# The last block of a fused ViT layer: three of the four hidden fills start before the expert is chosen, and ScalarE drains the block ahead

## What was changed

In the last block only, `hid0`, `hid1` and `hid2` are begun ahead: new fills `pre0` and `pre1` behind the logits, and `pre2` behind `fin@14`, issue the `w1` product with start=True and stop=False into the place of the `hid` fill; the mask is added behind it with stop=True once `onehot_t` is there. `hid3` stays whole, mask first. The places of block 15 change: `hid0` in 7, `hid1` in 8, `hid2` in 9, `hid3` in 7 behind `hid0`, `o2` in 8 behind `hid1`. The drain of `fin@14` becomes a ScalarE copy of 128x512 values into `conv1`, which frees `both`; VectorE does ReLU, residual and `out_sb` from that copy in a new entry `out@14`, behind its drains of the four `hid` fills, and the store of block 14 waits for it.

```diff
--- before.py
+++ after.py
@@ -64,13 +64,15 @@
 
 
 
-NONE = ("sum", "ln", "pow", "aw", "z")
+NONE = ("sum", "ln", "pow", "aw", "z", "pre", "out")
 
 CHOSEN_BY_DMA = range(3, BLOCKS - 2)
 USUAL, FIRST_TAP, TAP_PLACES = 0, 1, 6
 
 AT_THE_END = {f"{name}@{BLOCKS - 2}": k for name, k in (("hid0", 7), ("hid1", 8), ("hid2", 7), ("hid3", 8), ("o2", 9))}
-AT_THE_END |= {f"{name}@{BLOCKS - 1}": k for name, k in (("hid1", 7), ("hid2", 8), ("o2", 9))}
+AT_THE_END |= {f"{name}@{BLOCKS - 1}": k for name, k in (("hid0", 7), ("hid1", 8), ("hid2", 9), ("hid3", 7), ("o2", 8))}
+
+AHEAD = tuple(f"hid{f}@{BLOCKS - 1}" for f in range(FT - 1))
 PLACES = 10
 WARM_UP = 8
 CHUNK = 3
@@ -166,9 +168,9 @@
 def last_groups():
 
     m = BLOCKS - 1
-    return merged({-1: at(m, "z"), 2: at(m, "pz"), 3: at(m - 1, "hid0 hid1 hid2 hid3 o2"), 5: at(m, "yt"), 6: at(m, "lg"),
-                   7: at(m - 1, "fin"), 8: at(m, "ot"), 9: at(m, "hid0 hid1 hid2 hid3"), 15: at(m, "o2"),
-                   16: at(m, "fin")})
+    return merged({-1: at(m, "z"), 2: at(m, "pz"), 3: at(m - 1, "hid0 hid1 hid2 hid3 o2"), 5: at(m, "yt"),
+                   6: at(m, "lg pre0 pre1"), 7: [*at(m - 1, "fin"), *at(m, "pre2")], 8: at(m, "ot"),
+                   9: at(m, "hid0 hid1 hid2 hid3"), 10: at(m - 1, "out"), 15: at(m, "o2"), 16: at(m, "fin")})
 
 
 def whole_plan():
@@ -309,7 +311,7 @@
         filters_loaded = [sem(f"filters_loaded{k}") for k in range(SLOTS)]
         filters_used = [sem(f"filters_used{k}") for k in range(SLOTS)]
         xn_ready, upper_hidden = sem("xn_ready"), sem("upper_hidden")
-        lower_copied = sem("lower_copied")
+        lower_copied, out_ready = sem("lower_copied"), sem("out_ready")
         choices_stored, choices_loaded = sem("choices_stored"), sem("choices_loaded")
         y_ready, onehot_ready = sem("y_ready"), sem("onehot_ready")
         out_stored = [sem("out_stored0"), sem("out_stored1")]
@@ -362,7 +364,10 @@
 
             def store_block(m):
                 fin = f"fin@{m}"
-                sp.wait_ge(drained[places.of[fin]], places.nth[fin])
+                if m == BLOCKS - 2:
+                    sp.wait_ge(out_ready, 1)
+                else:
+                    sp.wait_ge(drained[places.of[fin]], places.nth[fin])
                 for half in range(HH):
                     rows = out.rearrange("b (c h q t) w -> b q h c (t w)", c=C, h=HH, q=NQ)
                     sp.dma_start(rows[m // NQ, m % NQ, half, :, :],
@@ -583,6 +588,21 @@
                                             ident[rows_of(h), rows_of(h)], start=True, stop=True)
                 return last
 
+            def from_both(to, weights, tokens, f, start, stop):
+
+                for r in range(2):
+                    for c in range(2):
+                        cols = slice(f * 128 + 64 * c, f * 128 + 64 * c + 64)
+                        last = T.matmul(to[rows_of(c), r, :], weights[rows_of(r), cols], tokens[rows_of(r), :],
+                                        start=start, stop=stop)
+                return last
+
+            def begin_hidden(full):
+                name, i = split(full)
+                wait_free(full)
+                wait_drained(f"yt@{i}")
+                from_both(place[places.of[full]], w1, y_t, int(name[3:]), start=True, stop=False)
+
             def fill(full):
                 name, i = split(full)
                 if name.startswith("pow"):
@@ -591,6 +611,8 @@
                     wait_drained("tap5@0")
                     T.matmul(z_ps[:, 1, 0:128], wqk[:, 0, :], wqk[:, 1, :], start=True,
                              stop=True).then_inc(a_written, 1)
+                elif name.startswith("pre"):
+                    begin_hidden(f"hid{name[3:]}@{i}")
                 if name.startswith(NONE):
                     return
                 wait_free(full)
@@ -680,18 +702,16 @@
                     wait_drained(f"ot@{i}")
                     if i == BLOCKS - 1 and f == FT - 1:
                         pe.wait_ge(upper_hidden, 1)
-                    cols = [slice(f * 128 + 64 * c, f * 128 + 64 * c + 64) for c in range(2)]
-                    for r in range(2):
-                        for c in range(2):
-                            if i not in CHOSEN_BY_DMA:
-                                T.matmul(mine[rows_of(c), r, :], mask_w[rows_of(r), cols[c]], onehot_t[rows_of(r), :],
-                                         start=True, stop=False)
-                    for r in range(2):
-                        for c in range(2):
-                            last = T.matmul(mine[rows_of(c), r, :], w1[rows_of(r), cols[c]], y_t[rows_of(r), :],
-                                            start=i in CHOSEN_BY_DMA, stop=True)
+                    ahead = full in AHEAD
+                    if i not in CHOSEN_BY_DMA:
+                        last = from_both(mine, mask_w, onehot_t, f, start=not ahead, stop=ahead)
+                    if not ahead:
+                        last = from_both(mine, w1, y_t, f, start=i in CHOSEN_BY_DMA, stop=True)
                     last.then_inc(done, 1)
                 elif name == "o2":
+                    if i == BLOCKS - 1:
+
+                        pe.wait_ge(upper_hidden, 2)
 
                     for part in range(2):
                         for r in range(2):
@@ -900,6 +920,10 @@
                 elif name == "aw":
                     act.wait_ge(a_written, 1)
                     A.copy(a_w[:, :], z_ps[:, 1, 0:128]).then_inc(a_ready, 1)
+                if full == f"fin@{BLOCKS - 2}":
+                    k = places.of[full]
+                    act.wait_ge(filled[k], places.nth[full])
+                    A.copy(conv1[:, :, 0:256], both[:, :, 0:256]).then_inc(drained[k], 1)
                 if name == "o2" and i >= BLOCKS - 2:
                     k = places.of[full]
                     act.wait_ge(filled[k], places.nth[full])
@@ -1148,6 +1172,16 @@
                     V.tensor_copy(z_sb[:, :], z_ps[:, 0, :])
                     settle()
                     V.tensor_tensor(z_sb[:, :], z_sb[:, :], z_ps[:, 1, :], ALU.add).then_inc(z_copied, 1)
+
+            def put_out(i, experts):
+
+                if i > 1:
+                    dve.wait_ge(out_stored[i % 2], 32 * (i // 2))
+                for r in range(2):
+                    by_half = [t[:, i % 2].rearrange("p (j r) w -> p j r w", r=2)[:, :, r] for t in (out_sb, h2)]
+                    last = V.scalar_tensor_tensor(by_half[0], experts[:, r].rearrange("p (j w) -> p j w", w=D), 0.0,
+                                                  by_half[1], ALU.max, ALU.add)
+                return last
 
             def drain(full):
                 name, i = split(full)
@@ -1185,7 +1219,12 @@
                     dve.wait_ge(filled[k], places.nth[full])
                     V.tensor_scalar(hidden[:, f, 1, :], place[k][:, 1, :], 0.0, None, ALU.max).then_inc(upper_hidden, 1)
                     return
-                if not name.startswith(MINE):
+                if name == "out":
+                    fin = f"fin@{i}"
+                    dve.wait_ge(drained[places.of[fin]], places.nth[fin])
+                    put_out(i, conv1[:, :, 0:256]).then_inc(out_ready, 1)
+                    return
+                if not name.startswith(MINE) or full == f"fin@{BLOCKS - 2}":
                     return
                 k = places.of[full]
                 mine, done = place[k], drained[k]
@@ -1219,13 +1258,7 @@
                         dve.wait_ge(lower_copied, i - (BLOCKS - 3))
                     V.tensor_tensor(o2_sb[:, :], o2_sb[:, :], mine[:, 1, :], ALU.add).then_inc(done, 1)
                 else:
-                    if i > 1:
-                        dve.wait_ge(out_stored[i % 2], 32 * (i // 2))
-                    for r in range(2):
-                        by_half = [t[:, i % 2].rearrange("p (j r) w -> p j r w", r=2)[:, :, r] for t in (out_sb, h2)]
-                        last = V.scalar_tensor_tensor(by_half[0], both[:, r, 0:256].rearrange("p (j w) -> p j w", w=D),
-                                                      0.0, by_half[1], ALU.max, ALU.add)
-                    last.then_inc(done, 1)
+                    put_out(i, both[:, :, 0:256]).then_inc(done, 1)
 
             def find_max(b):
                 def tile(r):
```

## What the kernel has to compute

```python
def reference(x, ...):
    h = _L0_tok_ref(x, conv1_w, ...)                  # dynamic 3x3 filter per pixel; (4, 4096, 64)
    h = h + _L0_attn_ref(_layernorm(h), Wq, bq, Wk, bk, Wv, bv)      # one head over the 4096 rows of an image
    h = h + _L0_ffn_ref(_layernorm(h), router_w, router_b, W1, b1, W2, b2)
    return h

def _L0_ffn_ref(x, router_w, router_b, W1, b1, W2, b2):   # 32 experts, 64 -> 16 -> 64, fp32
    xf = x.reshape(-1, D)
    logits = xf @ router_w.T + router_b
    idx = jnp.argmax(logits, axis=-1)
    h = jnp.einsum('nd,ndh->nh', xf, jnp.take(W1, idx, axis=0)) + jnp.take(b1, idx, axis=0)
    h = jax.nn.relu(h)
    out = jnp.einsum('nh,nhd->nd', h, jnp.take(W2, idx, axis=0)) + jnp.take(b2, idx, axis=0)
    return jax.nn.relu(out).reshape(x.shape)
```

## Baseline

| | before |
|---|---|
| median of 3 runs (lowest to highest) | 1124.98 us (1122.31 to 1128.04) |
| profiled execution, its time | 1123.26 us |
| profiled execution, span of the trace | 1121.5 us |
| TensorE matmul busy | 1089.0 us (97%) |
| VectorE busy | 528.6 us (47%) |
| ScalarE busy | 583.9 us (52%) |
| mean granted TensorE clock | 0.981 |

### One profiled run, no edit

How to read it: one execution, slowest core, us unless ns; L and a number is a source line. 1 busy time by engine, 2 the same in 40 slices (tenths; PEclk the granted TensorE clock), 3 DMA queues, 4 the chain that set the end, 5 groups by cost and what they waited for, 6 DMA issues and landing times.

```text
span 1121.5 us, 28714 instructions
## 1 busy us (share of the span) xinstructions
PE 1089.0 (97%) x12476; PEld 525.2 (47%) x12476; DVE 528.6 (47%) x1039; ACT 583.9 (52%) x656; POOL 14.8 (1%) x48
## 2 busy tenths in 40 slices
PE   7699999999999999999999999999999999999996
PEld 3233333445444454545444455555555555555543
DVE  6687756427055463635647364563423131402313
ACT  2356666555555464545546455454645455454552
POOL 4010000000000000000000000000000000000000
PEclk7799999999999999999999999999999999999998
DMA  6645612112035130332313123240100101010000
GB/s 154 146 109 132 151 42 58 38 41 65 13 71 117 39 96 15 69 77 67 81 40 84 24 68 79 52 94 11 45 7 12 40 11 41 11 42 11 2 1 20
DMA packets 22385, 63.87 MB, mean 57 GB/s; under 512 B 3550, under 2 KB 7454, under 8 KB 21868
## 3 DMA queue, kind: packets, MB, share of 16 engines
q1 hardware_dynamic: 22172, 61.77, 23.0%
q10 hardware_dynamic: 80, 0.16, 0.0%
HBM read 53.31 MB, written 5.47 MB: 52 GB/s over the span
## 4 chain that ended last, share of the span: by engine, by line
PE 95%; DMA 2%; DVE 1%; ACT 1%; issue 1%; SPq 0%; DVEq 0%
PE z_ps L735 39%; PE scores L724 38%; PE both L691 5%; PE both L706 4%; PE both L582 2%; DMA filter_ring<-filters 1%; PE both L714 1%; PE both L630 1%; PE both L620 1%; DMA xin<-x_dram 1%; PE both L651 1%; PE both L670 1%; PE both L661 1%; PE z_ps L706 1%; PE scores L691 0%
## 5 line engine op out<-in xcount | busy, mean ns | idle before, releaser
L955 ACT ACTIVATE probs<-scores 128x1024 f32<-128x1024 f32 x504 | 488.7, 1021 | 457.7 <-PE scores L724 457.7
L724 PE MATMUL scores<-g_t,keys_t 64*64 64x512 f32 x4096 | 511.1, 593 | 3.0 <-ACT g_t L934 1.2
L735 PE MATMUL z_ps<-probs,keys 64*64 64x512 f32 x4096 | 505.5, 590 | 0.0
L724 PEld LDWEIGHTS scores<-g_t,keys_t 64*64 64x64 f32 x4096 | 207.6, 134 | 240.9 <-issue 234.2
L735 PEld LDWEIGHTS z_ps<-probs,keys 64*64 64x64 f32 x4096 | 194.1, 133 | 190.8 <-issue 183.6
L1180 DVE SCALAR_TENSOR_TENSOR hidden<-both,chosen 128x1024 f32<-128x1024 f32 x44 | 53.9, 1225 | 200.6 <-PE both L691 190.4
L1125 DVE SCALAR_TENSOR_TENSOR tap_product<-filter_ring,w,xin 128x504 f32<-128x504 f32 (+1 forms) x120 | 89.2, 743 | 9.6 <-DMA filter_ring<-filters 5.9
L1130 DVE TENSOR_TENSOR hres<-hres,tap_product 128x504 f32<-128x504 f32 (+1 forms) x128 | 88.0, 688 | 11.1 <-issue 0.9
L691 PE MATMUL both<-y_t,w 64*64 64x512 f32 x464 | 63.5, 597 | 0.0
L706 PE MATMUL both<-hidden,w 64*64 64x512 f32 x448 | 56.7, 592 | 0.0
L1216 DVE COPY o_sb<-both 128x512 f32<-128x512 f32 x14 | 9.7, 691 | 85.3 <-PE both L706 85.3
(11 more groups left out here) (152 smaller groups left out, 552.2 us busy)
## 6 DMA issues: line engine op xcount, KB each, us to landing
filter_ring<-filters SPq DMA_DIRECT2D x90, 384.0 KB, 5.3
chosen<-choices SPq DMA_DIRECT2D x44, 256.0 KB
out_dram<-out_sb SPq DMA_DIRECT2D x32, 128.0 KB, 2.4
xin<-x_dram SPq DMA_DIRECT2D x6, 528.0 KB, 10.3
g_t<-g_t SPq DMA_DIRECT2D x24, 128.0 KB, 6.0
hidden<-once_dram SPq DMA_DIRECT2D x1, 930.0 KB, 13.5
choices<-onehot_t SPq DMA_DIRECT2D x22, 32.0 KB, 1.6
hidden<-once_dram SPq DMA_DIRECT2D x1, 576.0 KB, 5.3
```

Source lines behind the costliest of these rows:

```text
L724: last = T.matmul(scores[rows_of(h), c, r * 512:(r + 1) * 512], keys_t[rows_of(r), i // NQ % 2, k * 128 + 64 * h:k * 128 + 64 * h + 64], g ...
L735: last = T.matmul(z_ps[rows_of(c), h, :], keys[rows_of(h), i // NQ % 2, 2 * k + r, :], probs[rows_of(h), (2 * g + c) % RING, r * 512:(r + ...
L955: A.activation(probs[:, unit % RING, :], scores[:, c, :], ACT.Exp, scale=first_scale[:, 0:1] if n == 0 and g <= ASKED else SCALE).then_inc ...
```

## A guess before measuring

A chain of dependences, not one engine's load, sets the end. Gains of 0.6 (start), 4.1 (w1 work) and 0.6 (masks), less 0.5 (wait), sum to 4.8 us: 1124.98 to 1120.2, 0.42% less; range 1117.5 to 1123.2.

## Measured

Change in run time: -0.42%.

The kernel after takes 1121.32 us (median of 16, 1116.01 to 1122.71), the kernel before, measured beside it, 1125.15 us (median of 16, 1121.84 to 1128.26). The ratio is 0.9958, with a 95% interval of 0.9948 to 0.9968: 0.42% faster, which is 4.7 us (3.6 to 5.9). The interval reaches over the half per cent. The two medians alone differ by less, 3.8 us.

The account below looks back on a forecast made before the run.

Parts of the forecast that it names:

- the new wait: Before the fourth fill, which shares fill 0's place: waiting for VectorE's drain (0.69) to about 1105.2 takes 0.5 us off the gain.
- 4.1 us of w1 work: Fills behind the expert choice: w1 halves of fills 0 to 2 leave the path, 1.71, 1.56 and 0.86 us.
- the 0.6 us forecast for the mask products: Fills behind the one-hot turn: masks no longer at the half clock save 0.6 us; three masks then take 0.66.
- The earlier start: Last block, behind the choice: the one-hot turn starts at 1102.85 instead of 1103.43, 0.6 us earlier.
- The way to slower: Fourth fill and output matmuls: remaining gaps (0.75, 0.4 us) still halve the clock, adding about 5.5 us, giving 1125.8; no chance given.
- The store: Tail: the store of the block ahead is issued near 1108 and done before the last one; tail from ScalarE's last copy unchanged.

## Looking back

### Why the prediction was right, and which of its terms were off

**Direction and size.** The prediction was 0.42% faster, 1120.2 us; measured were 0.42% by the ratio (0.32 to 0.52%) and a median of 1121.32 us, 3.8 us below that of before. The main cause is shown: while VectorE chooses the experts, TensorE now does three `w1` products that do not need the choice. They leave the path behind the choice, and with the gap filled the granted clock stays at 1.00 up to the last output matmul, where before it was at 0.50 from 1101.9 to 1108.8. From the end of attention to the end of the span the kernel took 34.70 us before and 30.02 us after, 4.68 us less, against 4.8 forecast.

**How the 4.68 us divide.** With ScalarE's copy alone the stretch took 34.46 us (0.24 less). With the copy and the three products issued in the gap but thrown away and computed again later it took 31.92 us (2.54 less; the same work on the path, at full instead of half clock; the timed ratios of the two, 0.9994 and 0.9970 of the time before, are 2.7 us apart). With the products kept it takes 30.02 us (1.90 less; three products of 0.86 us, or 2.6, leave the path, and a wait comes in). Taken in this order, and with the new wait set against the moved work, the clock is the largest of the three parts. The prediction summed "4.1 us of w1 work" with two of the three products taken at or across the half clock (1.71, 1.56, 0.86); the sum is right, but about 1.5 us of that term (1.71 + 1.56 - 2 x 0.86) and the 0.6 us forecast for the mask products that leave the half clock are the clock's, not the work's. The Trainium skill, TensorE: Matmul & The Clock Gate, "HAM oscillation — how this bites in real kernels", describes a loss of this kind with waits for DMA: a wait between bursts of matmuls brings the half clock back, so that the next burst starts slow. The trace of before agrees, with a wait for VectorE: nothing on TensorE from 1100.7 to 1103.4, granted clock 0.50 from 1102, and the first w1 product behind it 1.71 us where a later one takes 0.86.

**The earlier start.** Foreseen 0.6 us; the turn of the one-hot rows starts 16.06 us behind attention instead of 16.63, 0.57 earlier, and at the full clock takes 0.35 us instead of 0.46, which the prediction did not count. With ScalarE's copy alone, which gives this earlier start and nothing else, the stretch was 0.24 us shorter and the time 0.9994 of that before (0.9981 to 1.0006): the clock falls all the same, and the fills started earlier run at half speed for longer. The prediction did not price the two halves of the change apart.

**Too little was allowed around the new wait.** The fourth fill shares its PSUM place with the first and waits for VectorE's drain of it; 0.5 us was taken off for that. In the trace TensorE stands idle for 0.45 us there. That size was right; two lengths around it were too small: the first mask alone takes 0.43 us until its drain can start, not 0.22, and the fourth fill restarted behind the wait takes 1.27, not 1.1. From the end of the turn to the first bias matmul before it took 7.24 us and after 3.31, 3.93 less, where the prediction's terms give 4.2; the 0.11 us of the turn make up for part of it. With the fourth fill in the place that the turned one-hot rows had left free, so that it waits for no drain, the stretch took 29.55 us, 0.47 less than after (one execution).

**The way to slower did not come, but a kernel close by shows it, at a smaller size.** The prediction feared that the remaining gaps drop the clock for the whole of the fourth fill and the output matmuls, for 5.5 us. In three executions of the kernel after the clock stayed at 1.00 through all of them. With ScalarE's copy taken out, TensorE's gap ahead of the turn is 0.86 us instead of 0.28, and in three executions of three the clock fell to 0.50, around the fourth fill; the stretch took 32.35, 32.12 and 32.20 us, of which 1.7 us in the first is the clock. So the fall costs 1.7 us there, not 5.5: the clock was back by about 1108.4, with most of the output matmuls still to come. In the profiled executions the copy's worth depends on what stands beside it: 0.24 us on the kernel before, 2.1 to 2.3 us on the filled gap. The timed runs do not confirm this: the products begun ahead without the copy came to 0.9965 of the time before (0.9947 to 0.9982), 0.8 us from the 0.9958 of the whole change, with intervals that hold both 0.6 and 2.3 us. So whether the clock falls without the copy in every execution stays open, and also whether the gap alone brings the fall or the store of block 14 beside it, which moves data just ahead of it in that kernel.

**The store.** Block 14's store was forecast to be issued near 1108, which is 21.2 us behind attention, and to be done before the last one. It is issued at 1111.35, 21.17 us behind attention; the DMA share is 0.00 from 1114.5 to 1117.0, before the last store moves its data. The part behind ScalarE's last copy is unchanged: 6.44 us from its start to the end of the span before (1115.06 to 1121.5), 6.38 after (1113.82 to 1120.2).

**Why three fills and not four.** The Trainium skill, PSUM — Partial Sum Buffer, "The four PSUM rules", says that two accumulation groups open at once in the same bank and the same 32-partition quadrant cannot both start with the clearing flag. The three open fills lie in six banks, and `both`, the rest, is needed by the turns meanwhile; no run here opened a fourth fill ahead.

### What to carry to other kernels

Where TensorE waits for a short chain on another engine, count both what the chain costs and what it does to the clock behind it: with ScalarE's copy alone a gap of 2.2 us (1101.3 to 1103.5) cost 2.5 us more in the matmuls that followed than the same gap filled with products of no use. Split a sum in PSUM by what each part depends on, and issue the part that is ready in the gap; then look for the gaps that remain, since here, in three executions of three, 0.6 us more of idle time ahead of the turn went with a return of the half clock. Test each half of a change alone before you drop one: by the stretches the copy is worth 0.24 us alone and 2.1 to 2.3 us beside the other half, though the timed ratios (0.9994, 0.9965 and 0.9958 for both) add up without such an effect, within intervals too wide to exclude it.

### What the runs showed of the hardware

Much of the difference between executions lies in their first 80 us. Two windows of the kernel before and, below, of the kernel after (length, busy of the engines, granted clock, DMA share, GB/s):

```profile
0.00:80.00 80.00, 60.74 (x464) 23.29 (x468) 56.45 (x113) 32.23 (x40) 14.75 (x48) 0.79 0.56 135
80.00:1085.00 1005.00, 1004.16 (x11664) 490.88 (x11656) 456.14 (x891) 542.56 (x604) 0.00 (x0) 1.00 0.22 52
```

```profile
0.00:80.00 80.00, 61.64 (x432) 23.32 (x436) 54.65 (x111) 29.64 (x37) 15.08 (x48) 0.72 0.57 135
80.00:1085.00 1005.00, 1004.16 (x11664) 503.44 (x11656) 457.98 (x893) 543.40 (x605) 0.00 (x0) 1.00 0.22 52
```

The start has a mean granted clock of 0.79 in one and 0.72 in the other; behind it, up to the end of attention, it is 1.00 in both, and attention's last product ends at 1086.80 and 1090.18. Nothing that the change touches runs there. Over ten executions of six kernels this end lies between 1085.85 and 1090.18 us, a spread of 4.3 us. The same kernel shows it too: without ScalarE's copy attention ended at 1085.85, 1086.70 and 1089.18, with a mean clock of the first 80 us of 0.81, 0.81 and 0.74. The stretch behind it repeats within 0.07 us in three executions of the kernel after, and within 0.23 in those three. The Trainium skill, TensorE: Matmul & The Clock Gate, "What's actually happening", says that how much of a kernel's start runs at the low clock varies from run to run; these starts agree. So a change of half a per cent near the end is read from the stretch it acts on, and the whole time only confirms it.
